# Householder reduction of a 128x128 matrix: the column sums taken from the product that gives the column's row form

### What does this kernel compute?

```python
deg = jnp.sum(A, axis=0) + jnp.sum(A, axis=1) - jnp.diagonal(A)
d_inv_sqrt = jnp.where(deg > 0, jax.lax.rsqrt(deg), 0.0)
L_norm = d_inv_sqrt[:, None] * (jnp.diag(deg) - A) * d_inv_sqrt[None, :]
_, U = jnp.linalg.eigh(L_norm)
agg = jnp.einsum('mn,bnd->bmd', U.T, features)
h = jax.nn.relu(agg @ W1 + b1)
return jnp.einsum('nm,bmd->bnd', U, h @ W2 + b2)
```

### What does the change do?

The column that is written for the next step is already masked, in both of its masks (two columns xp, of which the first is xm), and stands beside a copy of the identity in one tile IX of 130 columns. One product of xm, broadcast, with IX gives 130 columns in pX: the row form, the squared norm (column 128) and the sum for the rest (column 129). The entry under the diagonal is read from the row form. The 3-column product, its operand c3 and the unmasked column acol are gone. To write the masked column in one operation, both of its summands are masked beforehand (u1m, a1m).

```diff
-            def column_sums(r):
-                nc.vector.scalar_tensor_tensor(c3[:, :], masks[:, r % HT, :], acol[:, 0:1], acol[:, :], ALU.mult, ALU.mult).then_inc(cols_ready, 1)
-                nc.vector.tensor_tensor(xm[:, :], acol[:, 0:1], masks[:, r % HT, 0:1], ALU.mult).then_inc(xm_ready, 1)
...
-            link.mark(nc.vector.memset(acol[:, 1:2], 1.0))
-            link(nc.vector.tensor_copy(acol[:, 0:3:2], A[:, 0:1].broadcast_to([P, 2])))
+            link.mark(nc.vector.tensor_copy(IX[:, 0:P], ident))
+            link.sync()
             v.wait_ge(masks_ready, 1)
-            column_sums(0)
+            nc.vector.tensor_scalar(xp, masks[:, 0, 0:3:2], A[:, 0:1], None, ALU.mult).then_inc(xm_ready, 1)

             def reflect(turn, r):
-                e1, nxt = masks[:, r, 1:2], column(turn, r, 1)
+                e1, nxt, s2 = masks[:, r, 1:2], column(turn, r, 1), pX[:, P:P + 1]
+                keeps = masks[:, (r + 1) % HT, 0:3:2]
...
-                link.mark(nc.vector.tensor_scalar(sgn[:, :], pS[:, 1:2], 0.0, -1.0, ALU.is_ge, ALU.mult))
+                link.mark(nc.vector.tensor_scalar(sgn[:, :], pX[:, nxt], 0.0, -1.0, ALU.is_ge, ALU.mult))
...
-                v.wait_ge(xrow_ready, nth(turn, r) + 1)
...
                 v.wait_ge(masks_ready, nth(turn, r) + 2)
+                link.mark(nc.vector.tensor_scalar(u1m[:, :], keeps, u1[:, :], None, ALU.mult))
+                link.sync(1)
+                link.mark(nc.vector.tensor_tensor(ut2[:, :], utcol[:, :], nhinv[:, :], ALU.mult))
                 v.wait_ge(prow_ready, nth(turn, r) + 1)
                 link.mark(nc.vector.tensor_tensor_reduce(out=junk[:, :], in0=pP[:, 0:P], in1=urow[:, :], scale=1.0,
                                                          scalar=0.0, op0=ALU.mult, op1=ALU.add, accum_out=dot[:, :]))
-                link.sync(1)
-                link.mark(nc.vector.tensor_tensor(ut2[:, :], utcol[:, :], nhinv[:, :], ALU.mult))
                 link.mark(nc.vector.scalar_tensor_tensor(a1[:, :], pP[:, nxt], utcol[:, :], A[:, nxt], ALU.mult, ALU.add))
                 v.wait_ge(pcol_ready, nth(turn, r) + 1)
                 link.mark(nc.vector.tensor_tensor(p2[:, :], pC[:, 0:1], nhinv[:, :], ALU.mult))
-                link.sync()
+                link.sync(1)
+                link.mark(nc.vector.tensor_scalar(a1m[:, :], keeps, a1[:, :], None, ALU.mult))
+                link.sync(1)
                 link.mark(nc.vector.scalar_tensor_tensor(wcol[:, :], ut2[:, :], dot[:, :], p2[:, :], ALU.mult, ALU.add))
                 background(turn, r, "c")
                 link.sync()
-                link.mark(nc.vector.scalar_tensor_tensor(acol[:, 0:3:2], wcol[:, 0:1].broadcast_to([P, 2]), u1[:, :], a1[:, 0:1].broadcast_to([P, 2]),
-                                                         ALU.mult, ALU.add))
+                nc.vector.scalar_tensor_tensor(xp, u1m[:, :], wcol[:, :], a1m[:, :], ALU.mult, ALU.add).then_inc(xm_ready, 1)
                 background(turn, r, "d")
-                link.sync()
-                column_sums(r + 1)
...
             def reflect(turn, r):
-                a.wait_ge(sums_ready, nth(turn, r) + 1)
-                nc.scalar.activation(mu[:, :], pS[:, 0:1], ACT.Sqrt, bias=tiny[:, :]).then_inc(mu_ready, 1)
+                a.wait_ge(xrow_ready, nth(turn, r) + 1)
+                nc.scalar.activation(mu[:, :], pX[:, P:P + 1], ACT.Sqrt, bias=tiny[:, :]).then_inc(mu_ready, 1)
...
             def reflect(turn, r):
-                t.wait_ge(cols_ready, nth(turn, r) + 1)
-                nc.tensor.matmul(pS[:, 0:3], ones[:, :], c3[:, :], start=True, stop=True).then_inc(sums_ready, 1)
                 t.wait_ge(xm_ready, nth(turn, r) + 1)
-                nc.tensor.matmul(pX[:, 0:P], xm[:, :].broadcast_to([P, P]), ident, start=True, stop=True).then_inc(xrow_ready, 1)
+                nc.tensor.matmul(pX[:, 0:P + 2], xm.broadcast_to([P, P]), IX[:, :], start=True, stop=True).then_inc(xrow_ready, 1)
                 background(turn, r, "x")
```

More of the change, by code:

```diff
@@ L359, in eigenvectors @@
     hotrow = sb("hotrow", [P, 2 * P])
-    xm = sb("xm", [P, 1]); c3 = sb("c3", [P, 3]); sgn = sb("sgn", [P, 1]); two = sb("two", [P, 1]); s2t = sb("s2t", [P, 1])
+    IX = sb("IX", [P, P + 2]); sgn = sb("sgn", [P, 1]); two = sb("two", [P, 1]); s2t = sb("s2t", [P, 1])
     beta = sb("beta", [P, 1]); mu = sb("mu", [P, 1]); rmu = sb("rmu", [P, 1]); mu0 = sb("mu0", [P, 1]); u = sb("u", [P, 1])
@@ L363, in eigenvectors @@
     urow = sb("urow", [P, P])
-    A1 = sb("A1", [P, P]); ut2 = sb("ut2", [P, 1]); dot = sb("dot", [P, 1]); p2 = sb("p2", [P, 1]); wcol = sb("wcol", [P, 1]); a1 = sb("a1", [P, 1]); acol = sb("acol", [P, 3]); masks = sb("masks", [P, HT, 3]); nalpha = sb("nalpha", [P, 1]); u1 = sb("u1", [P, 1])
+    A1 = sb("A1", [P, P]); ut2 = sb("ut2", [P, 1]); dot = sb("dot", [P, 1]); p2 = sb("p2", [P, 1]); wcol = sb("wcol", [P, 1]); a1 = sb("a1", [P, 1]); u1m = sb("u1m", [P, 2]); a1m = sb("a1m", [P, 2]); masks = sb("masks", [P, HT, 3]); nalpha = sb("nalpha", [P, 1]); u1 = sb("u1", [P, 1])
     junk = sb("junk", [P, P])
@@ L372, in eigenvectors @@
     w_sum = sb("w_sum", [P, 2 * PAIR]); w_nm = sb("w_nm", [P, 2 * PAIR])
+    xp, xm = IX[:, P:P + 2], IX[:, P:P + 1]
     B = {n: sem(f"bg_{n}") for n in ("sum", "nm", "sq", "var", "sd", "ref", "scale", "h", "agg", "kept", "w1", "wsum", "wm", "wsq")}
@@ L377, in eigenvectors @@
     masks_ready = sem("masks_ready"); mask_step = sem("mask_step"); a_ready = sem("a_ready"); q_ready = sem("q_ready")
-    PER = 20
+    PER = 21
     def nth(turn, r):
@@ L479, in reflect @@
                 link.mark(nc.vector.reciprocal(rmu[:, :], mu[:, :]))
-                link.mark(nc.vector.tensor_scalar(sgn[:, :], pS[:, 1:2], 0.0, -1.0, ALU.is_ge, ALU.mult))
+                link.mark(nc.vector.tensor_scalar(sgn[:, :], pX[:, nxt], 0.0, -1.0, ALU.is_ge, ALU.mult))
                 link.sync(1)
[L482 to L485, removed]
+                link.mark(nc.vector.scalar_tensor_tensor(rmu[:, :], rmu[:, :], s2, mu[:, :], ALU.mult, ALU.add))
+                link.mark(nc.vector.tensor_scalar(s2t[:, :], s2, TINY, None, ALU.add))
+                link.mark(nc.vector.tensor_scalar(nalpha[:, :], pX[:, nxt], -1.0, None, ALU.mult))
+                link.mark(nc.vector.tensor_scalar(two[:, :], pX[:, P + 1:P + 2], 0.0, None, ALU.is_gt))
                 background(turn, r, "a")
@@ L490, in reflect @@
                 link.sync()
-                nc.vector.scalar_tensor_tensor(u[:, :], e1, beta[:, :], xm[:, :], ALU.mult, ALU.subtract).then_inc(u_ready, 1)
-                link.mark(nc.vector.scalar_tensor_tensor(nh[:, 0:1], pS[:, 1:2], beta[:, :], s2t[:, :], ALU.mult, ALU.subtract))
+                nc.vector.scalar_tensor_tensor(u[:, :], e1, beta[:, :], xm, ALU.mult, ALU.subtract).then_inc(u_ready, 1)
+                link.mark(nc.vector.scalar_tensor_tensor(nh[:, 0:1], pX[:, nxt], beta[:, :], s2t[:, :], ALU.mult, ALU.subtract))
                 link.mark(nc.vector.tensor_tensor(u1[:, :], beta[:, :], nalpha[:, :], ALU.add))
```

### Where does the old version spend its time?

One profiled execution on the slowest core, in us unless ns is written; L12 is line 12 of the kernel. 1 busy time (PEld: TensorE's weight loads), 2 busy tenths in 40 slices (PEclk: granted clock), 3 DMA queues, 4 the chain that ended last, 5 costly groups with the idle time before them and its releaser, 6 DMA issues. The chain is left out here.

```text
span 2305.3 us, 35751 instructions
## 1 busy us (share of the span) xinstructions
PE 1837.3 (80%) x9135; PEld 1428.0 (62%) x9135; DVE 1742.1 (76%) x7369; ACT 1208.3 (52%) x2947; POOL 116.7 (5%) x335
## 2 busy tenths in 40 slices
PE   3688899888439960499936999999589998999998
PEld 3566676666314320355625777777478887898887
DVE  5899999999889888766756655665377777777776
ACT  0255555555226760377623555555366666666665
POOL 0001110110000000000002111110000000000000
PEclk6555555555559985699978999999789999999998
DMA  4100000000000000000000000000201001101100
GB/s 125 42 1 0 0 0 0 0 0 0 1 1 1 1 1 0 1 2 3 3 11 10 19 27 18 18 18 27 83 1 37 10 28 37 37 1 37 37 19 19
DMA packets 29404, 38.99 MB, mean 17 GB/s; under 512 B 2749, under 2 KB 21886, under 8 KB 28030
## 3 DMA queue, kind: packets, MB, share of 16 engines
q1 hardware_dynamic: 29310, 37.88, 5.0%
HBM read 20.57 MB, written 17.30 MB: 16 GB/s over the span
## 5 line engine op out<-in xcount | busy, mean ns | idle before, releaser
L1646 ACT ACTIVATE ls_g<-ls_gates,ls_lbias 128x256 f32<-128x256 f32 (+2 forms) x624 | 304.0, 563 | 111.9 <-PE ls_gates L1608 57.5
L1575 PE MATMUL ls_gates<-ls_Xhi,ls_Wih_hi 128*128 128x256 f32 (+2 forms) x624 | 215.7, 357 | 65.0 <-DVE ls_Xhi L1745 45.8
L1575 PE MATMUL ls_gates<-ls_Xhi,ls_Wih_lo 128*128 128x256 f32 (+2 forms) x624 | 211.9, 352 | 0.0
L1575 PEld LDWEIGHTS ls_gates<-ls_Xhi,ls_Wih_hi 128*128 128x128 f32 x624 | 128.3, 206 | 78.8 <-DVE ls_Xhi L1745 50.2
L644 ACT ACTIVATE eig_mu<-eig_pS,tiny 128x1 f32<-128x1 f32 x126 | 32.9, 261 | 245.2 <-PE eig_pS L714 240.4
L1575 PE MATMUL ls_gates<-ls_Xlo,ls_Wih_hi 128*128 128x256 f32 (+2 forms) x624 | 142.9, 347 | 0.2
L721 PE MATMUL eig_pP<-IAQ,eig_u 128*128 128x128 f32 x252 | 95.7, 480 | 49.3 <-DVE eig_u L492 47.4
L1397 ACT ACTIVATE g_lane<-g_B 128x512 f32<-128x512 f32 x128 | 74.3, 593 | 115.7 <-PE g_B L1472 64.0
L1575 PEld LDWEIGHTS ls_gates<-ls_Xhi,ls_Wih_lo 128*128 128x128 f32 x624 | 128.3, 206 | 8.6
L1692 ACT ACTIVATE ls_g<-ls_c 128x512 f32<-128x512 f32 (+2 forms) x144 | 70.2, 487 | 115.7 <-DVEq L1731 115.7
L686 PE MATMUL eig_pD<-big,L_W 128*128 (+1 forms) x256 | 123.9, 586 | 2.5 <-ACT eig_pD L612 2.4
(11 more groups left out here) (467 smaller groups left out, 5039.7 us busy)
## 6 DMA issues: line engine op xcount, KB each, us to landing
rest<-x SPq DMA_DIRECT2D x16, 512.0 KB, 2.6
ls_xr<-rest SPq DMA_DIRECT2D x8, 1024.0 KB, 4.8
out<-ls_xr SPq DMA_DIRECT2D x16, 512.0 KB, 3.2
raw_Wih<-in_Wih SPq DMA_DIRECT2D x1, 1024.0 KB, 4.9
raw_Whh<-in_Whh SPq DMA_DIRECT2D x1, 1024.0 KB, 6.8
scratch<-g_lane SPq DMA_DIRECT2D x32, 16.0 KB
g_lane<-scratch SPq DMA_DIRECT2D x1, 512.0 KB, 3.8
L_W<-in_L_W SPq DMA_DIRECT2D x2, 128.0 KB
```

The costliest lines, as they stand in the source:

```text
L1575: return nc.tensor.matmul(G[l][:, q, 0:n].rearrange("p (w b) -> p w b", b=LB), Wx[w][:, w0 + q * P:w0 + (q + 1) * P], view(X(i, l, part), ...
L1646: return nc.scalar.activation(g[l][GATE[q]][:, 0:n], G[l][:, GATE[q], 0:n], ACT.Tanh if q == "g" else ACT.Sigmoid, bias=bias[:, (skip - 1) ...
```

### How long did it take before?

| what | value |
| --- | --- |
| median of 3 runs | 2311.25 us (2309.93 to 2312.65) |
| profiled execution | 2307.04 us, span 2305.3 us |
| TensorE busy in the span | 1837.3 us, 80% |
| VectorE busy in the span | 1742.1 us, 76% |
| the 126 square roots of the reduction | 37.1 to 596.3 us |
| window 37 to 596 us: TensorE, VectorE, ScalarE busy | 478.94, 509.12, 272.33 us |
| same window: granted TensorE clock | 0.55 of full speed |
| ScalarE's wait for the sums ahead of the root | 240.4 us in 125 waits |

### What was expected?

The prediction took the serial chain of 126 Householder steps as the bound: +9 us in about 90 steps with background work, 0 to -2 us in the other 36, summed as about +6 us to 2317 us, range 2297 to 2334.

### What happened to the run time?

Slower: a run takes 1.8% more time than it did.

The changed kernel takes 2352.68 us (median of 4 runs, 2350.28 to 2354.24); the kernel before takes 2310.59 us beside it (4 runs, 2307.39 to 2312.65). The ratio is 1.0182, 95% interval 1.0165 to 1.02: 42 us slower. The forecast was 2317 us.

The account below looks back on a forecast made before the run.

Parts of the forecast that it names:

- The product can start 0.26 us earlier, and is 0.20 to 0.31 us longer: Column-to-root link, unloaded step: squares removed save 0.26 us, 130 columns instead of 3 add 0.20 to 0.31 us.
- -0.06 to +0.05: Forecast net change in us of one unloaded Householder step, from the earlier start and the longer product.
- The small operations offset each other, zero: Two small mask operations go into gaps, and moving a two-column product forward offsets them; both put at zero.
- With background work the new product must queue: +0.1 us or a little more in 90 steps, +9 us: Householder steps with a background product holding TensorE: the new product waits, about +0.1 us each, +9 us in all.
- the other 36 at 0 to -2 us: Householder steps without background work behind the last product: forecast to give 0 to -2 us together.
- the 0.1 us that was said to be left of the 0.26 behind the queue: Steps with background work: some 0.1 us of the 0.26 us gain remains, against 0.20 to 0.31 us more product.
- The 1.16 us from column to root are on the path in every step: Stretch from written column to square root, 1.16 us, claimed on the path in every step; the root waits for nothing else.
- The way named for the other side: TensorE free at 187.5, added length hidden behind weight load: 0.26 us less some 0.15 gained in 126 steps, about 2298 us.

### Why was the prediction wrong?

The forecast was 2317 us, 6 us slower, in a range of 2297 to 2334; measured were 2352.68 us, 42 us slower (ratio 1.0182, 1.0165 to 1.02).

**The main cause was in none of its terms: it put the cost of moving VectorE's code at nothing, without a word on it.** Turns 3 to 16 of the 18 turns of seven steps are a rolled loop, 330 VectorE instructions long. The change shortened the straight code ahead of it by 23 instructions and so moved the loop's start from instruction 711 to 688. There the loop touches four instruction blocks of 128 instead of three, and for each of its 13 jumps back five blocks are fetched anew, 8 KB each: 117 instruction packets instead of 52. At each jump VectorE stood still for 2.5 us, for 0.7 to 0.9 us more some 23 instructions later, and for 0.3 and 0.2 us at the two further boundaries; summed over the stage, in the waits that the profile gives no releaser for, 33.5 + 10.8 + 4.5 us, and 3.1 us at the last boundary. With 24 tiny memsets ahead of the loop, which put it back at 711, the changed kernel took 2300.46 us (ratio to the kernel before 0.9943, 0.9927 to 0.9959) with 52 packets. The kernel before, moved by 106 memsets to the changed kernel's place in a block, took 2358.43 us (1.021, 1.0182 to 1.0238); moved by 129, to its own place in the next block, 2312.06 us (0.9993). So the place costs 2.1% in the old code, and 1.0182 / 0.9943 = 2.4% in the changed one; the change itself gives back 0.6%.

The Trainium skill bears on this in "Runtime: NRT & Kernel Launch", section "Instruction fetch mechanics": most engines have 32 KiB of instruction memory, fetched ahead in sequence only, and a taken branch to a page that is no longer held must wait for its fetch. The runs agree with this: as an estimate from that page's 32 KiB, three blocks of 8 KB and one fetched ahead would just fill it, and the fourth does not fit. The same page of the Trainium skill gives 16 KiB as the block; the packets here are of 8 KB, and a move by 128 instructions brings the same behaviour back, so 8 KB goes for this engine. In the changed kernel's trace the fifth fetch of a turn comes at 224.65 us, just after VectorE entered the loop's last block (the write of IX at 224.05), and the next jump, at 228.74 us, then stalls until 231.51. That it is this fetch that pushes out the jump's target is argued from the counts and these times, not shown by itself.

**"The product can start 0.26 us earlier, and is 0.20 to 0.31 us longer": held, at its lower end.** In an unloaded step the root follows the start of the 130-column product by 0.84 us, and that of the 3-column product by 0.63: 0.21 us. From column to root it is 1.12 instead of 1.16 us, inside -0.06 to +0.05. The modelled end plus 0.04 us was the right reading; the other one took the length from a consumer on VectorE, which starts 0.94 us behind a 128-column product, while ScalarE starts 0.84 us behind the 130-column one.

**"The small operations offset each other, zero": mis-sized in the unloaded steps.** A whole unloaded step went from 4.35 to 4.24 us, -0.11 with -0.04 from the link. The rest is the shorter way from the product with A to the column, 1.74 us instead of 1.80: the VectorE product of utcol and nhinv, which had stood between the reduction and the column's operations, is made before the reduction, in the wait for TensorE. In the loop this way takes 1.84 us in both kernels, so there it gains nothing.

**"With background work the new product must queue: +0.1 us or a little more in 90 steps, +9 us": this step failed too.** The background product does not hold the chain up. In the kernel before, the squares, the product that reads them and the root of the step that the forecast used are

```profile
187.23 0.22 DVE L522 SCALAR_TENSOR_TENSOR eig_acol<-eig_wcol,eig_u,eig_a 128x2 f32<-128x2 f32 x1
187.48 0.22 DVE L424 SCALAR_TENSOR_TENSOR eig_c<-eig_masks,eig_acol 128x3 f32<-128x3 f32 x1
...
187.76 0.59 PE L714 MATMUL eig_pS<-eig_c,ones 128*128 128x3 f32 x2
...
188.39 0.26 ACT L644 ACTIVATE eig_mu<-eig_pS,tiny 128x1 f32<-128x1 f32 x1 [2.15 <-PE eig_pS L714]
```

The product starts 0.28 us after the squares, as in an unloaded step (0.27), and 0.13 us before the modelled end of the background product, at 187.89: this trace already spoke against a queue. In the changed kernel with its loop put back, a step with the same background product ahead reads (timeline; PEld is the weight load):

```profile
197.01 1.06 PE L683 MATMUL eig_pD<-big,L_W 128*128 x2
...
197.41 0.22 DVE L522 SCALAR_TENSOR_TENSOR eig_IX<-eig_u1m,eig_wcol,eig_a1m 128x2 f32<-128x2 f32 x1
...
197.69 0.52 PEld L711 LDWEIGHTS eig_pX<-eig_IX 128*128 128x128 f32 x2 [0.34 <-DVE eig_IX L522]
...
197.86 0.64 PE L711 MATMUL eig_pX<-eig_IX 128*128 128x130 f32 x2
...
198.54 0.26 ACT L641 ACTIVATE eig_mu<-eig_pX,tiny 128x1 f32<-128x1 f32 x1 [1.63 <-PE eig_pX L711]
```

The weight load begins 0.28 us after the column, as in an unloaded step, while the background matmul still runs by its modelled end. The matmul follows 0.17 us later, but from weight load to root it is 0.85 us with background and without, and the root comes 1.13 us after the column, against 1.12 without. The product ahead did not hold the chain up: the new product's weights are loaded beside it. Where TensorE's clock stayed at its lower level, the loop's steps are still not faster: over turns 3 to 15 the first, second, fourth, fifth and sixth steps take 4.53, 4.65, 4.40, 4.65 and 4.40 us on average, where they took 4.51, 4.64, 4.39, 4.61 and 4.39. That is 0.01 to 0.04 us more each, and not 0.1.

The forecast's sum was off as well: 90 steps with background work at +9 us and the other 36 at 0 to -2 us make +7 to +9, about 2319 us, and not +6. And no row shows the 0.1 us that was said to be left of the 0.26 behind the queue.

**"The 1.16 us from column to root are on the path in every step": not alone, and the clock was left out.** In the kernel before, VectorE's own work from the column to the next step's first instruction (the squares, the masked column, three updates) takes 1.55 us in every step of turns 3 to 15, whether the root comes 1.16 us after the column or, at the upper level of the clock, 0.96. Two such places, first before, then in the changed kernel with its loop put back:

```profile
411.75 0.22 DVE L522 SCALAR_TENSOR_TENSOR eig_acol<-eig_wcol,eig_u,eig_a 128x2 f32<-128x2 f32 x1
...
412.71 0.26 ACT L644 ACTIVATE eig_mu<-eig_pS,tiny 128x1 f32<-128x1 f32 x1 [2.70 <-PE eig_pS L714]
...
413.30 0.17 DVE L479 RECIPROCAL eig_rmu<-eig_mu 128x1 f32<-128x1 f32 x1
```

```profile
417.19 0.22 DVE L522 SCALAR_TENSOR_TENSOR eig_IX<-eig_u1m,eig_wcol,eig_a1m 128x2 f32<-128x2 f32 x1
...
417.46 0.49 PE L711 MATMUL eig_pX<-eig_IX 128*128 128x130 f32 x2 [1.18 <-DVE eig_IX L522]
...
417.99 0.26 ACT L641 ACTIVATE eig_mu<-eig_pX,tiny 128x1 f32<-128x1 f32 x1
...
418.40 0.16 DVE L477 RECIPROCAL eig_rmu<-eig_mu 128x1 f32<-128x1 f32 x1
```

The change took the squares and the separate masked column off VectorE. So where the root comes early, 0.80 us after the column, the next step now starts 1.21 us after the column, 0.34 us sooner than before. A 130-column product takes 0.49 us at the upper level of the clock (2.4 GHz) and 0.64 at the lower (1.2 GHz), or 0.80 in an unloaded step. Over turns 3 to 15, 34 of 91 steps end with such an early root, and these give more than the whole gain of the loop: a turn takes 30.79 us on average against 31.46. In turn 12 they are the third, sixth and seventh steps, with 4.23, 4.09 and 4.09 us (before 4.54, 4.39 and 4.39); the other four are within 0.06 us of before.

The clock itself rose although the 3-column product is gone and TensorE is less busy: the granted clock is 0.66 between 100 and 550 us with the loop put back (312.07 us busy), against 0.55 between 100 and 560 us before (406.51 us busy). That the upper level makes these 0.3 us is read from the rows; no run held the clock fixed. Why the clock is higher at less work stays open.

The way named for the other side (TensorE free in time, the link's gain kept in all 126 steps) gave 2298 us, close to the 2300.46 us that the kernel takes once its loop is back in its place. That is luck: the gain comes from the third of the loop's steps in which the clock is at its upper level, and from the unloaded steps, not from all.

### What carries over to other kernels?

A change of instructions ahead of or inside a rolled loop moves the loop in the engine's instruction stream. Where a loop of several hundred instructions only just fits, look first at the count of instruction packets and for waits on "issue" once a turn, in both traces, before the change itself is blamed. A handful of idle instructions ahead of the loop, where the engine waits anyway, tells whether it is the place, and mends it: here 24 of them took the changed kernel from 1.8% slower to 0.6% faster. On a busy TensorE, ask when the weight load of the next product can start, not when the product ahead ends. And before a link is called the path, look at how long the waiting engine's own work takes beside it: here it was just as long (1.55 us), and a shorter link alone could have given nothing.

### What did the runs show of the hardware that was not expected?

- A loop of 330 VectorE instructions jumps back with no instruction stall while it touches three blocks of 128, and with 2.5 us of standstill, five fetches of 8 KB and up to 0.9 us at the next boundary once it touches four.
- The cost depends on the place modulo 128: the kernel before took 2312.06 us moved by one whole block and 2358.43 us moved by 105 instructions (106 memsets, one wait less).
- Straight code can pay at a block boundary too: with 24 memsets, the fourth step of the first turn took 4.51 us, the steps around it 4.25, with 0.23 us of VectorE's idle time on "issue" at the instruction 512 places ahead of the loop's start. At the next boundary, 128 instructions on, the step took 4.25 us all the same.
- Behind a background product that is modelled to end 0.38 us after the next one's weight load has begun (198.07 against 197.69), the consumer of the next one comes no later than without background (1.13 and 1.12 us).
